# Expert choice, ranks and lane rows made block by block in the second stage of a graph layer with a routed expert network

## The edit

VectorE now chooses the expert of block i-1 behind the output of block i, in a function of its own, and keeps a running sum of the choices. TensorE makes the ranks of block i-2 inside the sums of block i, behind the third partial product, with two matmuls. Behind the loop the lanes of blocks 0 to 8 are made together, and their lane rows in one operation of 9 x 128 columns; block 9 follows by itself. GpSimd makes no lane rows any more. The rank is within the expert, and the expert's first tile is added to the tile number alone. The node number is one payload of 16 bits in place of two with a third for padding, and the gate values (three payloads, scaled by 8192) are made behind the node numbers, ahead of the first gathered tile's norm. The diff is cut to its core.

```diff
+    def mark(self, ins):
         self.n += 1
         ins.then_inc(self.sem, 1)
-        self.eng.wait_ge(self.sem, self.base + self.n)
+        return self.n
+
+    def need(self, n):
+        self.eng.wait_ge(self.sem, self.base + n)
+
+    def link(self, ins):
+        self.need(self.mark(ins))
...
-            pool.wait_ge(s("slots_ready"), 1)
-            for i in range(POOL_HOTS):
-                last = pool.tensor_scalar(lane_hot[:, i, :], iota16[:, 0:P], slot_lane_f[:, i:i + 1], None, ALU.is_equal)
-            last.then_inc(s("lanes_ready"), 1)
...
+            def choose(i):
+
+                c = Chain(dve, s("routed"), i * 5)
+                of = bass.ds(i, 1)
+                dve.wait_ge(s("logits_done"), i + 1)
+                mine = logit[:, of, :].squeeze(1)
+                c.link(V.tensor_tensor(mine, bankB[:, bass.ds(i * NEXP, NEXP)], br_b[:, :], ALU.add))
+                c.link(V.tensor_reduce(top[:, of], mine, AX, ALU.max))
+                at_top = eqmax[:, of, :].squeeze(1)
+                c.link(V.tensor_scalar(at_top, mine, top[:, of], None, ALU.is_equal))
+
+                c.link(V.scalar_tensor_tensor(place[:, of, :].squeeze(1), at_top, -float(NEXP - 1),
+                                              not_top[:, of, :].squeeze(1), ALU.mult, ALU.add))
+                c.link(V.tensor_reduce(best[:, of], place[:, of, :].squeeze(1), AX, ALU.min))
+                V.tensor_scalar(hot[:, of, :].squeeze(1), iota8, best[:, of], None, ALU.is_equal).then_inc(s("chosen"), 1)
+
+            def add_hot(i):
+
+                dve.wait_ge(s("chosen"), i + 1)
+                dve.wait_ge(s("hot_summed"), i + 1)
+                V.tensor_tensor(hot_sum[:, bass.ds(i + 1, 1), :].squeeze(1), hot_sum[:, bass.ds(i, 1), :].squeeze(1),
+                                hot[:, bass.ds(i, 1), :].squeeze(1), ALU.add).then_inc(s("hot_summed"), 1)
...
                 graph_out(1, 1)
+                choose(0)
+                add_hot(0)
                 with dve.Fori(1, NT // 2) as m:
                     for par in range(2):
                         graph_out(m * 2 + par, par)
+                        choose(m * 2 + (par - 1))
+                        add_hot(m * 2 + (par - 1))
...
             ch = Chain(dve, s("dve_route"))
-            dve.wait_ge(s("logits_done"), NT)
             full = [P, NT, NEXP]
 
             def over_exp(ap):
                 return ap.unsqueeze(2).broadcast_to(full)
 
-            def over_tiles(ap):
-                return ap.unsqueeze(1).broadcast_to(full)
-            logits = bankB[:, 0:NT * NEXP].rearrange("p (i e) -> p i e", e=NEXP)
-            ch.link(V.tensor_tensor(logit[:, :, :], logits, over_tiles(br_b[:, :]), ALU.add))
-            ch.link(V.tensor_reduce(top[:, :], logit[:, :, :], AX, ALU.max))
+            ranks = bankC[:, 0:NT * NEXP].rearrange("p (i e) -> p i e", e=NEXP)
+
+            def rank_of(i0, i1):
+
+                picked = ch.mark(V.tensor_tensor(past[:, i0:i1, :], ranks[:, i0:i1, :], hot[:, i0:i1, :], ALU.mult))
+                ch.need(picked)
+                return ch.mark(V.tensor_reduce(slot_f[:, i0:i1], past[:, i0:i1, :], AX, ALU.add))
+
+            def tile_of(i0, i1):
+
+                return ch.mark(V.tensor_scalar(rank_tile[:, i0:i1], slot_f[:, i0:i1], P / 2 - 0.5, 1.0 / P, ALU.subtract,
+                                               ALU.mult))
+
+            def lane_of(i0, i1):
+
+                two = [P, i1 - i0, 2]
+                return ch.mark(V.scalar_tensor_tensor(slot_lane[:, i0:i1, :],
+                                                      rank_tile[:, i0:i1].unsqueeze(2).broadcast_to(two), -float(P),
+                                                      slot_f[:, i0:i1].unsqueeze(2).broadcast_to(two), ALU.mult, ALU.add))
+
+            def lane_hots(i0, i1):
+
+                n = i1 - i0
+                pairs = [P, n, P // 2, 2]
+                return V.tensor_tensor(lane_hot[:, i0:i1, :].rearrange("p i (h t) -> p i h t", t=2),
+                                       iota16[:, 0:P].rearrange("p (h t) -> p h t", t=2).unsqueeze(1).broadcast_to(pairs),
+                                       slot_lane[:, i0:i1, :].unsqueeze(2).broadcast_to(pairs), ALU.is_equal)
+            dve.wait_ge(s("ranked"), NT - 1)
+            ch.need(rank_of(0, NT - 1))
+            ch.need(tile_of(0, NT - 1))
+            ch.need(lane_of(0, NT - 1))
+            lane_hots(0, NT - 1).then_inc(s("lanes_ready"), 1)
+            choose(NT - 1)
+
             V.tensor_tensor(shifted[:, :, :], logit[:, :, :], over_exp(top[:, :]), ALU.subtract).then_inc(s("shift_ready"), 1)
-            ch.link(V.tensor_tensor(eqmax[:, :, :], logit[:, :, :], over_exp(top[:, :]), ALU.is_equal))
-
-            ch.link(V.scalar_tensor_tensor(place[:, :, :], eqmax[:, :, :], -float(NEXP - 1), not_top, ALU.mult, ALU.add))
-            ch.link(V.tensor_reduce(best[:, :], place[:, :, :], AX, ALU.min))
-            V.tensor_tensor(hot[:, :, :], over_tiles(iota8), over_exp(best[:, :]), ALU.is_equal).then_inc(s("chosen"), 1)
-
-            dve.wait_ge(s("exp_ready"), 1)
-            ch.link(V.tensor_reduce(esum[:, :], expo[:, :, :], AX, ALU.add))
-            ch.link(V.reciprocal(gate[:, :], esum[:, :]))
-            ch.link(V.tensor_tensor(gate[:, :], gate[:, :], pay[:, :, 2], ALU.mult))
-
-            dve.wait_ge(s("ranked"), 1)
-
-            ch.link(V.tensor_scalar(tiles_i[:, :], bankC[:, P:P + NEXP], P / 2 - 0.5, 1.0 / P, ALU.add, ALU.mult))
-            ch.link(V.tensor_tensor(before[:, :, :], tri8, tiles_i[:, :].unsqueeze(1).broadcast_to([P, NEXP, NEXP]), ALU.mult))
-            ch.link(V.tensor_reduce(first_slot[:, :], before[:, :, :], AX, ALU.add))
-            ch.link(V.scalar_tensor_tensor(place[:, :, :], over_tiles(first_slot[:, :]), float(P),
-                                           bankC[:, 0:NT * NEXP].rearrange("p (i e) -> p i e", e=NEXP), ALU.mult, ALU.add))
-            ch.link(V.tensor_tensor(place[:, :, :], place[:, :, :], hot[:, :, :], ALU.mult))
-            ch.link(V.tensor_reduce(slot_f[:, :], place[:, :, :], AX, ALU.add))
-
-
-            ch.link(V.tensor_scalar(slot_tile[:, :], slot_f[:, :], P / 2 - 0.5, 1.0 / P, ALU.subtract, ALU.mult))
-            V.scalar_tensor_tensor(slot_lane_f[:, :], slot_tile[:, :], -float(P), slot_f[:, :], ALU.mult,
-                                   ALU.add).then_inc(s("slots_ready"), 1)
-            dve.wait_ge(s("slots_ready"), 1)
+
+            dve.wait_ge(s("ranked"), NT)
+            tiled = ch.mark(V.tensor_scalar(tiles_i[:, :], bankC[:, P:P + NEXP], P / 2 - 0.5, 1.0 / P, ALU.add, ALU.mult))
+            ranked = rank_of(NT - 1, NT)
+            ch.need(tiled)
+            counted = ch.mark(V.tensor_tensor(before[:, :, :], tri8,
+                                              tiles_i[:, :].unsqueeze(1).broadcast_to([P, NEXP, NEXP]), ALU.mult))
+            ch.need(ranked)
+            placed = tile_of(NT - 1, NT)
+            ch.need(counted)
+            firsts = ch.mark(V.tensor_reduce(first_slot[:, :], before[:, :, :], AX, ALU.add))
+            ch.need(placed)
+            laned = lane_of(NT - 1, NT)
+            ch.need(firsts)
+            held = ch.mark(V.tensor_tensor(place[:, :, :], hot[:, :, :], first_slot[:, :].unsqueeze(1).broadcast_to(full),
+                                           ALU.mult))
+            ch.need(laned)
+            lane_hots(NT - 1, NT).then_inc(s("lanes_ready"), 1)
+            ch.need(held)
+            ch.link(V.tensor_reduce(slot_tile[:, :], place[:, :, :], AX, ALU.add))
+            ch.link(V.tensor_tensor(slot_tile[:, :], slot_tile[:, :], rank_tile[:, :], ALU.add))
             sh = [P, NT, TOKT]
-            V.tensor_tensor(tile_hot[:, :, :], tabs[:, T_IOTA:T_IOTA + TOKT].unsqueeze(1).broadcast_to(sh),
-                            slot_tile[:, :].unsqueeze(2).broadcast_to(sh), ALU.is_equal)
-            for i in range(POOL_HOTS, NT):
-                last = V.tensor_scalar(lane_hot[:, i, :], iota16[:, 0:P], slot_lane_f[:, i:i + 1], None, ALU.is_equal)
-            ch.link(last)
-            def send(v):
-                sh = [P, NT, NPAY // 2, TOKT]
-                V.tensor_tensor(sent[:, :, v:v + NPAY // 2, :], tile_hot[:, :, :].unsqueeze(2).broadcast_to(sh),
-                                pay[:, :, v:v + NPAY // 2].unsqueeze(3).broadcast_to(sh), ALU.mult).then_inc(s("sent_ready"), 1)
-
-            send(0)
+            ch.link(V.tensor_tensor(tile_hot[:, :, :], tabs[:, T_IOTA:T_IOTA + TOKT].unsqueeze(1).broadcast_to(sh),
+                                    slot_tile[:, :].unsqueeze(2).broadcast_to(sh), ALU.is_equal))
+            V.tensor_tensor(sent[:, :, 0, :], tile_hot[:, :, :], pay[:, :, 0].unsqueeze(2).broadcast_to(sh),
+                            ALU.mult).then_inc(s("sent_ready"), 1)
+
             dve.wait_ge(s("at_slots"), 1)
-            V.tensor_copy(node_i[:, :], bankC[:, 2 * P:2 * P + TOKT]).then_inc(s("nodes_ready"), 1)
```

(128 more changed lines are left out.)

## The computation

```python
# x: 1250 nodes x 512; 41250 edges
def gnn(x, wc, wn, bias, src, dst):
    alpha, beta = x @ wc, x @ wn
    sums = segment_sum(beta[dst], src)
    counts = segment_sum(ones, src)
    return alpha + sums / counts[:, None] + bias

def ffn(xt, Wr, br, W1, b1, W2, b2):        # 8 experts, 512 -> 512 -> 512
    logits = xt @ Wr + br
    G, idx = max(softmax(logits)), argmax(logits)
    h1 = relu(xt @ W1[e] + b1[e])           # for e = idx
    return G[:, None] * (h1 @ W2[e] + b2[e])

x = x + gnn(layernorm(x), wc, wn, bias, src, dst)
x = x + ffn(layernorm(x), Wr, br, W1, b1, W2, b2)
```

## Baseline

| what | value |
|---|---|
| median of 3 runs | 368.86 us (368.58 to 369.62) |
| span of the profiled execution | 370.1 us |
| its own instructions | 7224 |
| PE busy | 330.1 us (89%) |
| DVE busy | 215.0 us (58%) |
| ACT busy | 165.1 us (45%) |
| POOL busy | 59.3 us (16%) |

### One profiled run, no edit

How to read it: one execution, slowest core, us unless ns; L and a number is a source line. 1 busy time by engine, 2 the same in 40 slices (tenths; PEclk the granted TensorE clock), 3 DMA queues, 4 the chain that set the end, 5 groups by cost and what they waited for, 6 DMA issues and landing times.

```text
span 370.1 us, 7224 instructions
## 1 busy us (share of the span) xinstructions
PE 330.1 (89%) x1790; PEld 202.4 (55%) x1791; DVE 215.0 (58%) x779; ACT 165.1 (45%) x478; POOL 59.3 (16%) x78
## 2 busy tenths in 40 slices
PE   1889899999999999999999307899999999999983
PEld 0455566666566756888887203445445444454441
DVE  2899999999999971544444572243433334333340
ACT  1577698789788976444431300121312113122120
POOL 4111101110110000000000067711221112211121
PEclk9999999999999999999999655999999999999998
DMA  6920991000000001921111698960001000000000
GB/s 166 382 91 4 344 386 65 0 0 0 0 0 0 0 0 53 390 101 44 41 41 44 192 350 282 373 142 10 26 35 40 3 28 19 28 27 28 3 0 3
DMA packets 16333, 34.63 MB, mean 94 GB/s; under 512 B 1862, under 2 KB 2538, under 8 KB 16190
## 3 DMA queue, kind: packets, MB, share of 16 engines
q1 hardware_dynamic: 13278, 26.50, 20.2%
q0 software_dynamic: 3040, 7.96, 7.4%
HBM read 29.25 MB, written 7.09 MB: 98 GB/s over the span
## 4 chain that ended last, share of the span: by engine, by line
PE 34%; issue 33%; DVE 12%; POOL 11%; DVEq 1%; ACT 1%; POOLq 1%; ACTq 0%
PE bankA L1026 13%; DVE ring L661 6%; PE bankA L971 5%; PE bankB L991 5%; POOL mid L420 5%; PE bankC L1003 5%; POOL result L429 4%; PE bankB L1058 2%; DVE ring L659 2%; POOL taker L381 2%; PE bankT L1052 1%; PE bankR L954 1%; PE bankA L1069 1%; DVE stats L668 1%; DVEq L661 1%
## 5 line engine op out<-in xcount | busy, mean ns | idle before, releaser
L661 DVE TENSOR_SCALAR ring<-iota,lists 128x280 bf16<-128x280 f16 x330 | 87.8, 309 | 1.2
L461 ACT ACTIVATE ring<-iota,lane_half 128x128 bf16<-128x128 f16 x208 | 65.8, 395 | 2.1 <-DVE lists L636 2.1
L1155 PE MATMUL bankB<-w_sb,xT 128*128 x136 | 64.2, 617 | 1.3 <-ACT xT L581 0.8
L1164 PE MATMUL bankA<-w_sb,part 128*128 x136 | 61.4, 594 | 2.5 <-ACT part L588 1.3
L1026 PE MATMUL bankA<-beta,lhs 128*128 128x512 f32 x200 | 51.7, 402 | 0.0
L971 PE MATMUL bankA<-ring 128*128 128x280 bf16 (+27 forms) x603 | 46.1, 228 | 2.6 <-DVE ring L661 2.6
L588 ACT ACTIVATE part<-bankC,b_col 128x128 f32<-128x128 f32 x68 | 19.5, 369 | 57.5 <-PE bankC L1171 53.0
L971 PEld LDWEIGHTS bankA<-ring 128*128 128x128 bf16 x603 | 40.1, 97 | 6.1 <-DVE ring L661 3.5
L1155 PEld LDWEIGHTS bankB<-w_sb,xT 128*128 128x128 f32 x136 | 25.6, 198 | 28.2 <-issue 28.2
L880 DVE COPY hid<-bankB 128x512 f32<-128x512 f32 x17 | 11.8, 692 | 49.4 <-PE bankB L1155 42.8
L991 PE MATMUL bankB<-w_graph,xT 128*128 128x512 f32 x80 | 38.8, 630 | 1.2 <-ACT xT L472 1.2
(11 more groups left out here) (147 smaller groups left out, 342.2 us busy)
## 6 DMA issues: line engine op xcount, KB each, us to landing
w_sb<-in_L_ffn_W SPq DMA_DIRECT2D x16, 1024.0 KB, 12.0
node_rows<-xrow SPq DMA_DIRECT2D x10, 257.0 KB, 3.1
xrow<-in_x SPq DMA_DIRECT2D x9, 256.0 KB, 8.8
xrow<-in_L_ffn_b SPq DMA_DIRECT2D x1, 2048.0 KB
w_graph<-in_L_gnn_wn SPq DMA_DIRECT2D x4, 256.0 KB, 6.2
w_graph<-in_L_gnn_wc SPq DMA_DIRECT2D x1, 1024.0 KB, 8.8
tabs<-tables POOLq DMA_DIRECT2D x1, 604.0 KB, 5.3
mid<-node_rows,node_i POOLq DMA_INDIRECT x17, 4.7
```

The lines of the kernel that those rows point to most:

```text
L461: last = nc.scalar.activation(ring[:, r, 0:P], iota16[:, 0:P], ACT.Sign, scale=-1.0, bias=lane_half[:, bass.ds(i * TPC + r, 1)])
L661: last = V.tensor_scalar(ring[:, r, P:OH], iota16[:, :], key[:, bass.ds(i * TPC + r, 1)], 1.0 if r in on_act else 2.0, ALU.is_equal, ALU.mult)
L1155: last = mm(bankB[:, :], xT[:, c * P:(c + 1) * P], w1_sb[:, bass.ds(e * (KC * H) + c * H, H)], start=c == 0, stop=c == KC - 1)
L1164: last = mm(bankA[0][:, :], hidT[:, c * P:(c + 1) * P], w2_sb[:, bass.ds(e * (KC * H) + c * H, H)], start=c == 0, stop=c == KC - 1)
```

## On the chip

Change in run time: +8.9%.

The change made the kernel slower: 401.93 us median of 4 runs (400.5 to 403.76) against 368.72 us before (367.73 to 369.62), a ratio of 1.0892 with an interval of 1.0864 to 1.0921. That is 33.2 us more.

The account below looks back on a forecast made before the run. It took TensorE to set the second stage's period and a serial VectorE chain to set the routing: 368.9 + 17.6 - 1.3 = 385.2 us, taken as 386 for register work, range 379 to 395.

Parts of the forecast that it names:

- The direction and the wait: Second stage: choice of block i-2 ready at 181.9, TensorE there at about 179.8; slower by over 0.3%, chance 0.92.
- The size of the wait: Second stage: TensorE stands still 2.1 us, plus 0.1 us of rank matmuls, for blocks 2 to 9: 17.6 us more.
- the choice of six chained operations: VectorE in the second stage: 1.4 us over 8 columns, estimated from 1.76 us over 80 columns before.
- the moving addresses: Choice in the second stage: their register work may lengthen it, so 386 us was taken in place of 385.2.
- The step that failed: Second stage, TensorE: 2.2 us a block from standing still and rank matmuls alone; no term for a lower clock.
- The sum: Whole kernel: 368.9 us before, plus 17.6 in the second stage, less 1.3 in the routing, 385.2 us.
- The routing: VectorE's serial chain between second stage and expert network: 2.0 us less from 8.0 us, 1.3 us net.
- the give-back: Before the first normalised tile: gate work of 2.4 us against 1.72 us of VectorE idle time returns about 0.7 us.
- the net gain: Routing: 2.0 us saved less about 0.7 us for the gate work, 1.3 us.

## Review

### Why the prediction was wrong: the wait was seen, the clock behind it was not

**The main cause.** TensorE reaches the ranks of block i-2 behind the third partial product of block i, and the choice that they need is made only after VectorE's output and norm of block i-1. TensorE waits up to 2.6 us in each of the eight turns, 19.7 us in all (22.9 us of such waits over the run, less the 1.15 and 2.07 us of the two behind the loop). Behind seven of the eight, those of about 2.5 us, it then runs for some 3 us (once for 6 us) at a granted clock of about 0.5; behind the first, of 1.89 us, the clock stays at 1.00. A turn grew on average from 6.15 to 10.57 us, 35.4 us in all, and the kernel from 368.7 to 401.9 us. With the two rank matmuls behind the last partial product and nothing else changed it took 369.0 us, as fast as before.

**The direction and the wait: right.** The prediction said that the choice comes too late for the third partial product and that the loop cannot absorb it. A kernel with the ranks behind the seventh, where the wait is 0.28 us, took 373.3 us.

**The size of the wait: too small.** The prediction gave the choice of six chained operations 1.4 us and the turn 2.2 us more, 17.6 us in all. In the loop the six ran from 184.56 to 186.43, 1.87 us, and TensorE waited 2.56 us and not 2.1. The same six with fixed addresses took 1.28 us, on block 9 behind the loop (243.49 to 244.77) and on block 0 ahead of it (154.56 to 155.84), and it is the choice of block 0 for which TensorE waited only 1.89 us. So the arithmetic was priced well, and the moving addresses, for which the prediction set aside 0.8 us in the whole kernel, were not. The rows of the third of the six operations show it: beside ten operations of 231 ns stand eight register instructions of 57 to 64 ns, one for each of the eight choices made in the loop.

```profile
L740 DVE TENSOR_SCALAR mid<-mid,top x10: 230/231/232, 154.9 to 243.9; - x8, 128x8 f32<-128x8 f32 x2
L740 DVEq FUSED_REGOPS  x8: 57/60/64, 163.6 to 239.6; - x8
```

The columns are the count, the shortest, median and longest duration in ns, and the first and last start. With the wait filled by matmuls whose result nobody reads, a turn still took 2.76 us more than with the ranks last: 22.1 us where 17.6 were forecast.

**The step that failed: the clock.** The sum priced the matmuls behind the wait as those ahead of it, about 0.25 us each. In the fourth of the eight turns they took 2.91 us for six, and the four transposes 0.95 us and not 0.60, at a granted clock of 0.52. With the 2.56 us of idle time filled by ten matmuls whose result nobody reads, the clock stayed at 1.00, the six took 1.64 us, and the kernel fell from 401.9 to 391.7 us. That term is 11.9 us in the profiled execution, all in seven of the eight turns, and 10.3 us by the timed runs, and it was missing altogether. The range of 379 to 395 us was built around a wait alone. The Trainium skill, on the page "TensorE: Matmul & The Clock Gate", section "HAM oscillation — how this bites in real kernels", describes a kernel whose engine waits some 3 to 5 us between bursts and starts every burst at the low clock. The traces here agree in part: waits of 2.52 to 2.56 us were enough, but in four of seven turns the burst began at 1.00 and the clock fell 0.6 to 1.2 us later, and waits of 1.89 and 0.28 us were followed by 1.00. The same page, section "What's actually happening", gives the levels as 1.2 and 2.4 GHz.

**The routing: right at its start, and only partly for its reason.** The prediction took 2.0 us off the way to the node numbers; the trace shows 2.2 us (13.95 to 11.8 us from the last output). It then gave 0.7 us back because the gate work stands ahead of the first norm, and came to 1.3 us net; the trace shows 1.2 us. The reason for the give-back was wrong, so the agreement of the net gain is luck: with the ranks behind the last partial product and the gate work put behind the norm, the first norm began 7.65 us behind the node numbers, and with the gate work ahead of it 7.35 us behind them (368.5 and 369.0 us). What holds up the norm is that the gathered rows come later behind their numbers: the norm began 7.2 us behind them in the changed kernel and 6.3 us behind them before. Why is open. The numbers came 7.9 us after the issue of the last loads of the second weight matrix in the changed kernel (240.19 to 248.07) and 10.05 us after it before (206.24 to 216.29), and the norm 15.1 and 16.4 us after it. That would fit earlier numbers that wait behind these 4 MB, but in every run with the change the numbers came at the same 7.9 us, so none tests it.

**The sum of it.** In the profiled executions 22.1 us of waiting, 11.9 us of low clock and 1.35 us for the rank matmuls and what comes with them (6.32 against 6.15 us a turn with the ranks last) make the 35.4 us of the eight turns. Some 2 us come back in the routing and behind it (165.7 us from the last output to the end, against 167.8), no more than timed runs of one kernel differ by. By the medians of the timed runs the wait cost 22.7 us, the clock 10.3 us, and all the rest of the change came to 0.3 us, together the 33.2 us.

### What to carry to other kernels

When a product is slipped into another engine's stream, its place counts and not its size: find when its operand is ready in the same turn, and put it behind that. Here a place seven partial products further on, behind the last, costs 0.17 us a turn in place of 4.4 us. When a forecast holds a repeated wait of TensorE, of some 2.5 us as here, give it a case in which the matmuls behind the wait run at the lower clock: here that added about half as much again as the wait.

### What the runs showed of the hardware that was not expected

- Waits of 2.52 to 2.56 us, after work at a granted clock of 1.00, were followed by some 3 us at 0.50 (once 6 us), seven times of seven, and in four of them the clock fell only 0.6 to 1.2 us after the engine had resumed. Waits of 1.89 us (once) and of 0.28 us were followed by 1.00. A kernel with 80 matmuls more, which only fill the wait, was 10.3 us faster.
- Six chained operations of VectorE over 8 columns took 1.28 us with fixed addresses (twice, ahead of the loop and behind it) and 1.87 us with addresses from the loop's registers, with gaps of up to 0.2 us between them in place of 0.03 to 0.04 us.
- One operation of 9 x 128 columns in 16-bit numbers took 0.76 us (the lane rows of blocks 0 to 8), 0.66 ns a column, where seven rows of 128 columns took 1.38 us one by one in the kernel before, 1.54 ns a column. The new form took 0.22 us on the one row of block 9, so the gain comes from joining the rows and not from the form.
